# Cross-attention with a routed feed-forward on one core: order of the opening, issuer of the w2 loads, form of the first-layer biases

## The diff under test

The opening takes k and q side by side (stage order k, q, kr0, qr0, kr1, qr1, ...); ScalarE copies the kr stages and VectorE the qr stages, and ScalarE issues the first q diagonal. VectorE clears slot 0 of each diagonal early, GpSimd slot 1. The router's constants come later, and the selection matrices wait only for the masks they use. The nine loads of w2 and d2 leave SyncE's last body and are issued by GpSimd at nine places of the first body. b1 and d1b are loaded as 36 rows of 128 in the opening and turned by one transpose. The diff, cut:

```diff
-        PRE = ["ctxT", "xT", "k", "kr0", "kr1", "kr2", "kr3", "q", "qr0", "qr1", "qr2", "qr3", "v"]
+        PRE = ["ctxT", "xT", "k", "q", "kr0", "qr0", "kr1", "qr1", "kr2", "qr2", "kr3", "qr3", "v"]
 ...
+                     (b1_raw[0:E * FC, :], b1_rows), (b1_raw[E * FC:, :], d1b_rows)]
 ...
-            def load_ffn():
-                for e in range(E):
-                    sp.dma_start(w2_sb[...], w2_v[:, e]).then_inc(ffn_loaded, 16)
-                sp.dma_start(w2_sb[:, E * FC * C:]..., d2_v).then_inc(ffn_loaded, 16)
-                    sp.dma_start(b1_sb[:, 0:E * FC]..., b1_v).then_inc(ffn_loaded, 16)
-                    sp.dma_start(b1_sb[:, E * FC:], d1b_v).then_inc(ffn_loaded, 16)
 ...
             def body(g, no, pre, post):              # SyncE
-                if not pre:
-                    load_ffn()
 ...
+            pool.memset(k_diag[:, 1, :, :, :].bitcast(F32), 0.0).then_inc(diag_cleared, 1)
+            pool.memset(q_diag[:, 1, :, :, :].bitcast(F32), 0.0).then_inc(diag_cleared, 1)
 ...
+            def load_w2(e):
+                pool.dma_start(w2_sb[:, e * FC * C:(e + 1) * FC * C].rearrange("p (c d) -> p c d", c=FC),
+                               w2_v[:, e] if e < E else d2_v).then_inc(ffn_loaded, 16)
 ...
                 if pre:                              # GpSimd, body
                     rstd(0, g.plus(1))
+                if not post:
+                    load_w2(0)
                 if pre:
                     norm_x(g.plus(1))
                 if post:
                     rstd(1, g.plus(-1))
+                if not post:
+                    load_w2(1)
                 if pre:
                     add_bo(g.plus(1))
+                if not post:
+                    load_w2(2)
                 shifts(g, 2)
                 shifts(g, 3)
+                if not post:
+                    load_w2(3)
 ...
             def prologue(g, no):                     # ScalarE
-                for name in PRE:
-                    if name == "q":
-                        scale_q()
-                    stage(name, g.plus(1), no)
+                stage("ctxT", g.plus(1), no)
+                scale_q()
+                stage("xT", g.plus(1), no)
+                stage("k", g.plus(1), no)
+                stage("q", g.plus(1), no)
+                act.wait_ge(consts, SHIFT_AT)
+                stage("kr0", g.plus(1), no)
+                stage("kr1", g.plus(1), no)
+                stage("kr2", g.plus(1), no)
+                stage("kr3", g.plus(1), no)
+                act.wait_ge(consts_v, SEL_V)
+                q_diagonal(act, g, 4, no)
+                stage("v", g.plus(1), no)
                 turn_copy(g, 4, no)
 ...
+                elif name == "b1":                   # TensorE, stage
+                    rows_n = (E + 1) * FC
+                    mm = pe.transpose(ps[:, 0:rows_n], b1_raw, ident[0:rows_n, 0:rows_n])
 ...
+            made(dve.memset(k_diag[:, 0, :, :, :].bitcast(F32), 0.0))
 ...
+            made(dve.memset(q_diag[:, 0, :, :, :].bitcast(F32), 0.0))
 ...
-            made(dve.memset(k_diag[:, :, :, :, :].bitcast(F32), 0.0))
-            made(dve.memset(q_diag[:, :, :, :, :].bitcast(F32), 0.0))
 ...
             def prologue(g, no):                     # VectorE
                 low("k", g.plus(1), no)
                 low("q", g.plus(1), no)
+                for m in range(HG):
+                    at = no[f"qr{m}"]
+                    dve.wait_ge(stage_filled, at.n + 1)
+                    dve.tensor_copy(q_rows[:, 0, m, :], stage_bank[at.bank]).then_inc(stage_copied[at.bank], 1)
+                dve.wait_ge(stage_filled, no["b1"].n + 1)
+                dve.tensor_scalar(b1_sb[:, :], stage_bank[no["b1"].bank][:, 0:(E + 1) * FC], WSCALE, None, ALU.mult)\
+                   .then_inc(stage_copied[no["b1"].bank], 1)
+                router_consts()
```

More of the change, by code:

```diff
@@ L71, in cross_attention_moe @@
     w1_v = w1.rearrange("e d f -> d e f")
+    b1_rows = b1.rearrange("e (c p) -> (e c) p", p=P)
+    d1b_rows = d1b.rearrange("(c p) -> c p", p=P)
     w2_v = w2.rearrange("e (c p) d -> p e c d", p=P)
     d2_v = d2.rearrange("(c p) d -> p c d", p=P)
-    b1_v = b1.rearrange("e (c p) -> p e c", p=P)
-    d1b_v = d1b.rearrange("(c p) -> p c", p=P)
     with ExitStack() as stack:
@@ L121, in cross_attention_moe @@
         early = probs[:, :, :, :].rearrange("p m j t -> p (m j t)")
+        b1_raw = early[0:(E + 1) * FC, 3 * 4 * P:3 * 4 * P + P]
         sel_raw = early[:, 0:3 * 4 * P].rearrange("p (r n) -> p r n", r=3)
@@ L215, in cross_attention_moe @@
         vb_spread = sem("vb_spread")
+        diag_cleared = sem("diag_cleared")
         consts_s = sem("consts_s")
@@ L288, in stages_of @@
             if c < 0:
-                return PRE + ["bo"] + turns
+                return PRE + ["b1", "bo"] + turns
             if c == NG:
@@ L295, in stages_before @@
             return sum(len(stages_of(i)) for i in range(-1, c))
-        FOR_QK, SMALL = 4, 10
+        FOR_QK, SMALL = 4, 12
         POOL_CONSTS, S_CONSTS, V_CONSTS = 21, 3, 14
-        IDENT_AT = 7
+        IDENT_AT, SEL_AT, SHIFT_AT, SEL_V = 7, 10, 13, 9
         ROUTE, ROUTE_DIF, ROUTE_CHOSEN, ROUTE_WEIGHED = 25, 10, 12, 20
@@ L362, in read_table, with rows_ready, q_diagonal @@
                 skip_runtime_bounds_check_because="VectorE made the table, and clamps it")[1]
+        def rows_ready(eng, no, which):
+            for m in range(HG):
+                made = no[f"{which}{m}"]
+                hold(eng, stage_copied[made.bank], made.at + 1)
+        def q_diagonal(eng, g, s, no):
+            q = Seq(g, s)
+            if not q.there:
+                return
+            if q.s == 0:
+                assert s in (0, G) and "qr0" in no
+                rows_ready(eng, no, "qr")
+            if not (g.static and q.b < 2):
+                hold(eng, st_filled, HG * q.b - HG)
+            for j in range(4):
+                rows_j = slice(32 * j, 32 * j + (32 if j else 3 * D))
+                eng.dma_start(q_diag[rows_j, q.slot, :, j, :].bitcast(F32),
+                              q_rows[rows_j, q.par, :, q.s * P:(q.s + 1) * P].bitcast(F32))\
+                   .then_inc(q_placed[q.slot], 16)
         block = stack.enter_context(nc.Block())
@@ L373, in row @@
                 return v.rearrange("(a n) -> a n", a=1).to_broadcast([n, v.shape[0]])
-            small = [(wq_sb[:, :], wq), (qb_col[:, :], bq.rearrange("(p a) -> p a", a=1)),
-                     (wk_sb[:, :], wk), (kb_col[:, :], bk.rearrange("(p a) -> p a", a=1)),
+            small = [(wk_sb[:, :], wk), (kb_col[:, :], bk.rearrange("(p a) -> p a", a=1)),
+                     (wq_sb[:, :], wq), (qb_col[:, :], bq.rearrange("(p a) -> p a", a=1)),
                      (wv_sb[:, :], wv), (wo_sb[:, :], wo),
@@ L379, in _ @@
                      (rb_row[:, 0:2], row(br)), (rb_row[:, 2:RD], row(bg)),
-                     (b2_sb[0:E, :], b2), (b2_sb[E:E + 1, :], row(d2b, 1))]
+                     (b2_sb[0:E, :], b2), (b2_sb[E:E + 1, :], row(d2b, 1)),
+                     (b1_raw[0:E * FC, :], b1_rows), (b1_raw[E * FC:, :], d1b_rows)]
             assert len(small) == SMALL + FOR_QK
@@ L402, in load_ctx @@
                 sp.dma_start(ctx_sb[:, g.par, :, :], ctx_v[:, bass.ds(G * g.n, G), :]).then_inc(ctx_loaded[g.par], 16)
[L404 to L408, removed]
             def k_diagonal(g, s, no):
@@ L416, in k_diagonal @@
                     assert s in (0, G) and "kr0" in no
-                    rows_ready(no, "kr")
+                    rows_ready(sp, no, "kr")
                 if not (g.static and q.b < 2):
@@ L424, in k_diagonal @@
                       .then_inc(k_placed[q.slot], 16)
[L426 to L440, removed]
             def send_shift(g, s, no):
@@ L461, in prologue @@
                 k_diagonal(g, 4, no)
+                sp.wait_ge(diag_cleared, 2)
                 k_diagonal(g, 5, no)
-                q_diagonal(g, 4, no)
                 k_diagonal(g, 6, no)
@@ L467, in body @@
             def body(g, no, pre, post):
-                if not pre:
-                    load_ffn()
-                q_diagonal(g, 1, no)
+                q_diagonal(sp, g, 1, no)
                 k_diagonal(g, 3, no)
                 send_shift(g, 1, no)
-                q_diagonal(g, 2, no)
+                q_diagonal(sp, g, 2, no)
                 k_diagonal(g, 4, no)
@@ L477, in body @@
                 send_shift(g, 2, no)
-                q_diagonal(g, 3, no)
+                q_diagonal(sp, g, 3, no)
                 k_diagonal(g, 5, no)
                 send_shift(g, 3, no)
-                q_diagonal(g, 4, no)
+                q_diagonal(sp, g, 4, no)
                 k_diagonal(g, 6, no)
@@ L553, in _ @@
             rstd(0, Group(0, 0))
-            made(pool.memset(shift_col[:, :], 0.0))
             for r in range(3):
@@ L559, in _ @@
                                         pattern=[[-32, HG], [-8, 4], [-1, D]], channel_multiplier=1))
```

(55 more changed lines are left out.)

## What the kernel has to compute

```python
# x: (32, 128, 128), ctx: (32, 128, 96); 16 heads of 8; E = 8 experts, FF = 512, top 2
q = (layernorm(x) @ Wq + bq)   # split into heads
k = (ctx @ Wk + bk)
v = (ctx @ Wv + bv)
attn = softmax(clip(q @ k.T * 8 ** -0.5, -1e4, 1e4))
x = x + (attn @ v) @ Wo + bo
t = layernorm(x)
rp = softmax(t @ Wr + br)                      # two shares: routed, dense
vals, idx = top_k(softmax(t @ Wg + bg), 2)     # cw: their normalised weights
h = relu(einsum('td,edf->tef', t, W1) + b1)
eo = einsum('tef,efd->ted', h, W2) + b2
dense = relu(t @ D1 + d1b) @ D2 + d2b
out = x + rp[..., 0:1] * einsum('te,ted->td', cw, eo) + rp[..., 1:2] * dense
```

## The kernel as it stood

| what | value |
|---|---|
| time, median of 3 runs | 521.34 us (520.29 to 523.03) |
| profiled execution: its time | 519.97 us |
| profiled execution: span | 518.2 us |
| PE busy | 444.3 us, 86% |
| DVE busy | 313.5 us, 60% |
| ACT busy | 302.9 us, 58% |
| POOL busy | 213.2 us, 41% |
| DMA moved | 48.19 MB |

### Profiler output for the unedited kernel

One profiled execution on the slowest core, in us unless ns is written; L12 is line 12 of the kernel. 1 busy time (PEld: TensorE's weight loads), 2 busy tenths in 40 slices (PEclk: granted clock), 3 DMA queues, 4 the chain that ended last, 5 costly groups with the idle time before them and its releaser, 6 DMA issues.

```text
span 518.2 us, 15268 instructions
## 1 busy us (share of the span) xinstructions
PE 444.3 (86%) x4314; PEld 340.1 (66%) x4315; DVE 313.5 (60%) x951; ACT 302.9 (58%) x766; POOL 213.2 (41%) x314
## 2 busy tenths in 40 slices
PE   2276888999999999999980889999999999999994
PEld 1143545656556656566650468989888898889993
DVE  4626688888898898888872635723332333333337
ACT  2134877768577775766840456656555565556672
POOL 6004105372754818447261060414444544455500
PEclk9977999999999999999996599999999999999998
DMA  5424554344443435344376210221222222122168
GB/s 151 126 57 89 129 134 80 90 111 89 111 100 85 110 82 125 77 101 95 76 200 103 60 42 22 69 58 49 62 65 64 66 61 66 54 75 61 37 223 264
DMA packets 83476, 48.19 MB, mean 93 GB/s; under 512 B 18292, under 2 KB 79298, under 8 KB 83442
## 3 DMA queue, kind: packets, MB, share of 16 engines
q1 hardware_dynamic: 77730, 36.87, 31.2%
q0 software_dynamic: 4416, 8.53, 5.0%
q10 hardware_dynamic: 1296, 2.36, 1.5%
HBM read 17.70 MB, written 11.67 MB: 57 GB/s over the span
## 4 chain that ended last, share of the span: by engine, by line
PE 55%; DVE 13%; issue 12%; SPq 6%; POOL 5%; ACT 3%; DMA 3%; DVEq 1%; POOLq 0%; ACTq 0%
PE bank L1210 17%; PE bank L1198 12%; PE bank L975 4%; PE bank L945 4%; PE bank L960 3%; PE bank L1035 3%; POOL routed_rows L615 2%; PE bank L1245 2%; PE bank L987 2%; POOL ln_rstd L550 1%; PE bank L1046 1%; DVE ln_raw L1286 1%; DVE tok L1296 1%; SPq L422 1%; SPq L389 1%
## 5 line engine op out<-in xcount | busy, mean ns | idle before, releaser
L907 ACT ACTIVATE probs<-bank,b_sb 128x128 f32<-128x128 f32 x416 | 118.8, 369 | 78.7 <-PE bank L1198 77.2
L1210 PE MATMUL bank<-w_sb,probs 128*128 (+1 forms) x832 | 117.9, 285 | 2.1 <-ACT probs L907 1.5
L1210 PEld LDWEIGHTS bank<-w_sb,probs 128*128 128x128 f32 x832 | 100.9, 191 | 6.4 <-issue 3.7
L683 POOL DMA_INDIRECT expert_out<-probs,row_all x72 | 69.7, 969 | 84.8 <-DVE probs L1695 83.1
L1348 DVE TENSOR_REDUCE score_max<-bank 128x4 f32<-128x512 f32 x128 | 87.0, 684 | 19.2 <-PE bank L945 17.9
L615 POOL DMA_INDIRECT routed_rows<-pay,slot_at x64 | 66.7, 1043 | 70.0 <-DVE slot_at L1484 47.1
L784 ACT ACTIVATE probs<-bank 128x512 f32<-128x512 f32 x128 | 72.6, 592 | 38.9 <-PE bank L960 20.3
L945 PE MATMUL bank<-k_diag,q_rows 128*128 128x512 f32 x128 | 57.8, 463 | 21.0 <-DMA k_diag<-k_rows 13.2
L1198 PE MATMUL bank<-xn,w_part 128*128 128x128 f16 x864 | 64.7, 220 | 6.6 <-issue 5.9
L1198 PEld LDWEIGHTS bank<-xn,w_part 128*128 x864 | 56.7, 98 | 12.0 <-issue 8.4
L960 PE MATMUL bank<-q_diag,k_rows 128*128 128x512 f32 x128 | 60.9, 486 | 3.7 <-DMA q_diag<-shiftT 1.9
(11 more groups left out here) (165 smaller groups left out, 647.9 us busy)
## 6 DMA issues: line engine op xcount, KB each, us to landing
k_diag<-k_rows SPq DMA_DIRECT2D x128, 64.0 KB
q_diag<-q_rows SPq DMA_DIRECT2D x96, 64.0 KB
row_all<-routed_rows SPq DMA_DIRECT2D x72, 65.0 KB
row_all<-in_L_ffn_W_dram ACTq DMA_DIRECT2D x8, 256.0 KB, 3.0
pay<-pay SPq DMA_DIRECT2D x8, 256.0 KB, 2.7
w_sb<-in_L_ffn_W_dram SPq DMA_DIRECT2D x8, 256.0 KB, 4.9
k_rows<-expert_out SPq DMA_DIRECT2D x4, 512.0 KB, 5.7
q_rows<-expert_out SPq DMA_DIRECT2D x4, 512.0 KB, 10.0
```

Of the source, the lines that this page charges most:

```text
L683: pool.indirect_dma_start(expert_out, bass.IndirectOffsetOnAxis(ap=row_sb[:, j, C + 1:ROW].bitcast(I32), axis=0), y_sb[:, j, :], None, bou ...
L907: act.activation(hid[:, parity(k), c, :], hid_bank[parity(k)][:, c * P:(c + 1) * P], ACT.Relu, bias=bias[:, c:c + 1]).then_inc(relu_done, 1)
L1210: mm = pe.matmul(y_bank[parity(k)][:, 0:C], hid[:, parity(k), c, :], w2_e[:, c * C:(c + 1) * C], start=(c == 0), stop=(c == FC - 1))
```

## On the chip

Faster: a run takes 2.7% less time than it did.

The changed kernel takes 508.42 us (median of 4 runs, 507.25 to 509.91), the kernel before 522.18 us beside it. The ratio is 0.9733, with a 95% interval of 0.9675 to 0.9792: faster, by 13.8 us of the medians. The profiled execution after took 509.91 us, with a span of 508.0 us against 518.2 us before, so the two traces show 10.2 us of the gain: the execution traced before, at 519.97 us, was faster than the four timed runs of that kernel (520.29 to 525.12 us), and the one traced after was the slowest of its four.

A forecast was written before the change was run, and what follows sets the result against it. It took SyncE's queue to be the limit where the last attention group begins, and one chain to set the opening. From 521.3 us, less 15 and 10.5 plus 2, it forecast 498 us, between 491 and 507 us.

The forecast's parts named there:

- three terms: Whole kernel: 15 us back at the last group, 10.5 us at the opening, 2 us charged for loads in the first.
- The loads in the first body: First attention group: nine 256 KB loads issued there by GpSimd were charged 2 us against the gains.
- two ways in which they might act: First group: loads share the DMA engines with the diagonals, and GpSimd issues them between its shifts; 2 us charged.
- The opening: Start of kernel: clearing diagonals ahead, half on GpSimd, and alternating stages bring the first score 10.5 us earlier.
- The first score: Opening: the first score comes near 25.5 us instead of 36.31 us, counted as 10.5 us earlier.
- the start of the spreads: Opening: with diagonals half cleared ahead, half on GpSimd, spreads start near 13.5 us; k's was held until 22.79 us.
- The eight spreads: Opening: eight alternating stages, at the 3.70 us that four take today, end near 21 us.
- The last step: End of the opening: 4.5 us allowed for the transfer of the diagonals before the first score.
- The last group: Start of last attention group: emptying SyncE's queue of weights and biases gives back 15 us, 12.26 wait plus about 3.
- the 12.26 us taken as wholly free: Start of last attention group: TensorE's whole 12.26 us stand until 283.88 us is expected back.
- 3 us of clock: Last group after TensorE's restart at clock 0.55: about 3 us of the half-clock stretch come back.
- The way to a slower kernel: First group: each of nine loads delays a shift or diagonal some 5 us, ending near 541 us; slower 0.03.

## Afterwards

### Why the prediction was wrong

The direction was right; the forecast of 498 us, 23 us below, was not, and 508.4 us lies above the range, which ended at 507 us. The sum had three terms, and each missed on the same side. What the kernel gained came from its last two bodies, 10.7 us in the traces, because SyncE's list no longer puts weights and biases ahead of the diagonals there; the 6.7 us that the opening gained were spent again in the first attention body, on the loads put there.

**The loads in the first body: 2 us charged, 7 us paid.** This is the largest miss. The first attention body grew from 32.16 to 39.21 us. With the nine 256 KB loads moved to the last body and all else as changed it took 32.43 us; with the old opening and the loads in the first body, 39.16 us. So the loads cost it 6.8 us with the new opening and 7.0 us with the old, and the shorter opening is not the cause.

The prediction named two ways in which they might act, the DMA engines and GpSimd's list, and charged 2 us for both together, worked out from no row. The step that failed is this term: the price was some 7 us, and most of it was paid at one place. Three loads, issued in a row, were in flight when the last shift of the body went out, a transfer of 16 KB that brings values made from a sequence's score maxima into `q_diag`. It landed after 5.23 us instead of 3.03, TensorE waited 4.14 us for it, and then ran the next 6.3 us at a granted clock of 0.50, the 1.2 GHz level. Without the loads it waited 1.62 us and went on at full clock. Here is the first body of six traces, cut at the issue of that shift and at TensorE's restart behind it (us), with the granted clock of 4 us in the middle of the first part, from some 12 us into the body on:

| kernel | body | to the issue | issue to restart | restart to the end | clock |
|---|---|---|---|---|---|
| before | 32.16 | 24.92 | 3.12 | 4.12 | 0.96 |
| changed, loads moved to the last body | 32.43 | 25.22 | 3.09 | 4.12 | 1.00 |
| changed, only those three loads left here | 37.75 | 25.90 | 6.44 | 5.41 | 0.94 |
| changed, v copied ahead of the q diagonal | 38.18 | 26.18 | 5.72 | 6.28 | 1.00 |
| changed | 39.21 | 27.58 | 5.32 | 6.31 | 0.54 |
| old opening, loads here | 39.16 | 26.70 | 6.57 | 5.89 | 0.67 |

From the issue of the shift on, the loads cost 4.4 to 5.2 us in all four kernels that have them, the one with three loads too (those with the new opening against the second row, the old opening against the first). The rest, 0.7 to 2.4 us ahead of the issue, is large where TensorE's clock stayed low longer: the changed kernel and the one with v copied first issue the same loads at the same places and differ there by 1.4 us. What starts this part was not taken apart by a run. GpSimd's list held no shift, since before each one GpSimd stood waiting for VectorE's maxima, 19.9 us in all; but beside the first loads two operations of VectorE took 1.20 and 1.84 us instead of 0.86 and 0.69, and with v copied first 1.41 and 1.48 us, so they do not explain the difference of 1.4 us either.

The Trainium skill's page "DMA: Bandwidth & Descriptors", section "Queues, rings and completion order", says that each DMA engine goes round between the queues that it has work for, a packet at a time. The trace fits that, without ruling out another order of service: a small transfer of SyncE's queue lands late while GpSimd's loads keep the engines at a share of 1.01. The Trainium skill's page "TensorE: Matmul & The Clock Gate", section "HAM oscillation", describes matmuls that restart slow after a wait for data; here that is the 0.50 behind the wait of 4.14 us.

**The opening: 10.5 us forecast, 6.7 us found.** The first score was put at 25.5 us, which is 10.8 us ahead of the 36.31 us before and not the 10.5 of the sum, and came at 28.93. The step that failed is the start of the spreads, put at 13.5 us: they started at 15.99, because a copy of a selection mask on VectorE, which takes 0.41 us elsewhere, took 4.43 us and held the low part of k behind it, which the spreads read. The eight spreads then took 7.7 us to the issue of the diagonals, as estimated. The last step, 4.5 us allowed for the diagonals, took 5.2 us, since the copy of v stood behind ScalarE's issues of the q diagonal; with v copied first it took 4.45 us. From the first score to the first body it took 5.3 us instead of 4.6, at a granted clock of 0.52 instead of 1.00. The loads and the transposition of the biases, which the opening now holds, were charged nothing; the old opening with them took 1.95 us longer, and what they cost the new one no run separates.

**The last group: 15 us forecast, 10.7 us found.** The mechanism was right: with SyncE's list empty of loads there, TensorE's wait of 12.26 us fell to 0.66 us, and the old opening with this half alone shows the same (64.83 us for the last two bodies, against 65.09 with the full change and 75.81 before). This is the main cause of the measured gain. What counts is the place in the list: with the nine loads issued by GpSimd within the last body, the last two bodies took 67.98 us, so 7.8 of the 10.7 us stayed. How much is due to the weights, whose issues took SyncE from 264.28 to 271.38 us, and how much to the biases, from there to 276.94 us, no run separates. The step that failed is the 12.26 us taken as wholly free, with 3 us of clock added to it. In the stretch from 271.6 us to the first dense matmul TensorE's idle time fell by 9.3 us, from 15.9 to 6.6 (36.1 less 20.2 busy before, 25.4 less 18.8 after), and its busy time by 1.4 us. VectorE's normalisation of the tokens ran from 270.7 to 276.2 us before, in the shadow of the stall; it runs at the same times now, the maxima stand behind it in VectorE's list, and TensorE waits for them, 1.60 us at the longest. The clock then falls again, to 0.52, so only part of the slow stretch came back. (The 0.55 that the prediction took for the restart is the clock from 290 us on; from the restart at 283.9 us to there it was 0.50.)

The way to a slower kernel that the prediction named, about 5 us for each of nine loads, did not come true in its size: the nine together cost about 7 us, and most of it hung on the loads in flight at one transfer. The 13.8 us between the medians and the 10.2 us between the two traces differ by 3.6 us that no trace here locates.

### What to carry to other kernels

Loads moved out of a list that stalls have to land somewhere: price the new place by the transfer that ends a wait there, not by the loads' bytes or by their share of the DMA engines' time. A stall hides other work; before its whole length is counted as gain, look at what ran in its shadow. And a small flat charge is the wrong form where TensorE's clock falls after one wait: part of the wait is paid again behind it, here 1.3 to 2.2 us behind a transfer that came 2.2 to 3.5 us later.

### What was not expected of the hardware

- A load of 2 KB in single elements held SyncE's list for 4.44 us, right behind a larger one of the same kind, while eight loads of 256 KB took 6.23 us together.
- Waits of 3.87, 4.14 and 5.20 us for a shift were followed by stretches at a granted clock of 0.50, 0.50 and 0.65; a wait of 1.62 us was followed by one at 1.00.
- In the traces of all four kernels with the new opening, VectorE's copy of a selection mask and a small mask operation of GpSimd began 0.31 or 0.32 us apart and took 4.43 us and 4.26 or 4.27 us, while the large load of x kept the DMA engines busy at a share of 0.87 to 0.92. The busy DMA engines alone do not do it: in the kernel before, two such copies took 0.41 us each at shares of 0.85 and 1.09, with no mask operation of GpSimd beside them. What holds the two is open.
